# Second layer norm by square root and reciprocal, its mean from two FFN columns, and a one-pass low-rank product for the last two tiles

## What was changed

The row mean of x1 is no longer an ACT pass with an accumulator: two more columns of -1/256 are put behind the 392 FFN columns (set once by small ACT copies), and VectorE copies one PSUM column per tile. The sum of squares moves to one iteration later on ACT. The variance step on VectorE and the `pow` on GpSimd are replaced by a square root on ACT, with its scale and bias, and a reciprocal on VectorE, for tiles 0-1 and 2-3 in pairs and from tile 4 on singly. The table that holds the square root is loaded on ACT in iteration 11. The stores stand alone in GpSimd's queue. For tiles 6 and 7 the turned low-rank rows are copied once in full 32 bit and multiplied by a full 32-bit matrix in one matmul in place of three; that matrix is one more ACT copy from PSUM.

```diff
--- before.py
+++ after.py
@@ -43,11 +43,15 @@
     T = N // P
     C = N // P
     FW = D + GR + G
+    MEAN = FW
+    FWM = FW + 2
     TILE_SHIFT = P.bit_length() - 1
     assert E == 4 and D == 2 * P and GR == P and ctx_w.shape[1:] == (D, D) and w_base.shape == (D, D)
 
 
     EXTRA_AT = 6
+    STD_GROUPS = [(0, 2), (2, 4), (4, 5), (5, 6), (6, 7), (7, 8)]
+    FULL_DELTA = (T - 2, T - 1)
     PASSES = [("main", t) for t in range(EXTRA_AT)] + [("extra", e) for e in range(1, E)] + \
              [("main", t) for t in range(EXTRA_AT, T)]
     NP = len(PASSES)
...
@@ -295,10 +303,12 @@
         hmT_done = sem("hmT_done")
         hmT_hi_done = sem("hmT_hi_done")
         hmT_lo_done = sem("hmT_lo_done")
+        hmT_full_done = sem("hmT_full_done")
+        lora_b_full_done = sem("lora_b_full_done")
         delta_done = sem("delta_done")
         result_done = sem("result_done")
 
-        CONSTS = 17 + E - 1
+        CONSTS = 19 + E - 1
 
         def passes(hi, lo, w_hi, w_lo):
 
...
@@ -434,10 +446,6 @@
                 pool.wait_ge(x1_done, passes_before_ffn(t))
                 pool.tensor_tensor(res[:, t], xs[:, t], bias[:], ALU.add).then_inc(biased, 1)
 
-            def rstd_second(t):
-                pool.wait_ge(var2_done, t + 2)
-                pool.tensor_tensor(rstd2[:, t:t + 2], var2[:, t:t + 2], minus_half[:, 0:2], ALU.pow).then_inc(rstd2_done, 2)
-
             def store(t):
                 pool.wait_ge(result_done, t + 1)
                 pool.indirect_dma_start(out_rows, bass.IndirectOffsetOnAxis(column(row_of, t), 0),
@@ -446,11 +454,6 @@
             for t in range(T):
                 add_bias(t)
             for t in range(T):
-                if t >= STORES_BEHIND:
-                    store(t - STORES_BEHIND)
-                if t % 2 == 0:
-                    rstd_second(t)
-            for t in range(T - STORES_BEHIND, T):
                 store(t)
             pool.wait_ge(rows_out, 16 * T)
 
@@ -471,6 +474,9 @@
             sc.wait_ge(consts_pool, CONSTS)
             sc.activation(neg_ident[:], ident[:], ACT.Copy, scale=-1.0).then_inc(neg_ident_done, 1)
             sc.activation(ident_r[:], ident[:], ACT.Copy).then_inc(ident_r_done, 1)
+            for k in range(KC):
+                sc.activation(ffn_hi[:, k, MEAN:FWM], mean_column[:], ACT.Copy, scale=-1.0 / D).then_inc(mean_columns_done, 1)
+                sc.activation(ffn_lo[:, k, MEAN:FWM], mean_column[:], ACT.Copy, scale=0.0).then_inc(mean_columns_done, 1)
             sc.wait_ge(gates_in, 32)
             sc.activation(gates[:], gates_raw[:], ACT.Tanh).then_inc(gates_done, 1)
             ctx_upper(0)
@@ -492,10 +498,11 @@
 
             def ffn_upper(k):
                 sc.wait_ge(ffn_turned, k + 1)
-                sc.activation(ffn_hi[:, k], ps_ffn[0][:, 0:FW], ACT.Copy).then_inc(ffn_hi_done, 1)
+                sc.activation(ffn_hi[:, k, 0:FW], ps_ffn[0][:, 0:FW], ACT.Copy).then_inc(ffn_hi_done, 1)
 
             def lora_b_upper():
                 sc.wait_ge(lora_b_turned, 1)
+                sc.activation(lora_b_full[:], ps_ffn[0][:, 0:D], ACT.Copy).then_inc(lora_b_full_done, 1)
                 sc.activation(lora_b_hi[:], ps_ffn[0][:, 0:D], ACT.Copy).then_inc(lora_b_hi_done, 1)
 
 
@@ -546,22 +553,27 @@
                 sc.activation(silu[:, p % 2], ps_first[p % 2][:, 0:D], ACT.Silu, scale=column(rstd1, COL[p])).then_inc(silu_done, 1)
 
             def hm_upper(t):
-                upper(t, ps_hmT, P, hmT_hi[:, t % 2], hmT_done, hmT_hi_done, delta_done)
+                if t not in FULL_DELTA:
+                    upper(t, ps_hmT, P, hmT_hi[:, t % 2], hmT_done, hmT_hi_done, delta_done)
+                else:
+                    sc.wait_ge(hmT_done, t + 1)
+                    sc.activation(hmT_full[:, t % 2], ps_hmT[:, 0:P], ACT.Copy).then_inc(hmT_full_done, 1)
 
             def x1_upper(t):
                 upper(t, ps_x1_turned[t % 2], D, two(x1T_hi, t), x1T_done, x1T_hi_done, ffn_done)
 
             def stats2(t):
-                sc.wait_ge(x1_done, passes_before_ffn(t))
                 if t == 0:
                     sc.wait_ge(ffn_mean_done, 4)
                 else:
                     sc.wait_ge(sumsq2_done, t)
-                sc.activation(stat_out[:], xs[:, t], ACT.Identity, scale=-1.0 / D,
-                              accum_out=column(neg_mean2, t)).then_inc(mean2_done, 1)
                 sc.wait_ge(mean2_done, t + 1)
                 sc.activation(stat_out[:], xs[:, t], ACT.Square, bias=column(neg_mean2, t),
                               accum_out=column(sumsq2, t)).then_inc(sumsq2_done, 1)
+
+            def std_second(t, end):
+                sc.wait_ge(sumsq2_done, end)
+                sc.activation(std2[:, t:end], sumsq2[:, t:end], ACT.Sqrt, bias=eps_column[:], scale=1.0 / D).then_inc(std2_done, end - t)
 
             sc.wait_ge(extra_tile_done, 1)
             _, extra_at = nc.values_load_multi_w_load_instructions(
@@ -596,12 +608,16 @@
                 if j == 0:
                     x1_upper(0)
                     x1_upper(1)
-                if a_tile(j):
-                    stats2(j)
+                    sc.preload_act_table_set("sqrt_and_others")
                 if a_tile(j - 2):
                     hm_upper(j - 2)
                 if j >= 1 and a_tile(j + 1):
                     x1_upper(j + 1)
+                if a_tile(j - 1):
+                    stats2(j - 1)
+                    for t, end in STD_GROUPS:
+                        if end == j:
+                            std_second(t, end)
                 for e in EXTRA_COPIED_IN.get(i, ()):
                     extra_x(e)
                 for c in FFN_MEAN_IN.get(i, ()):
@@ -693,7 +709,9 @@
             def turn_hm(t):
                 pe.wait_ge(hm_done, t + 1)
                 if t >= 1:
-                    pe.wait_ge(hmT_lo_done, t)
+                    pe.wait_ge(hmT_lo_done, min(t, FULL_DELTA[0]))
+                    if t > FULL_DELTA[0]:
+                        pe.wait_ge(hmT_full_done, t - FULL_DELTA[0])
                 else:
                     pe.wait_ge(act_done, NP)
                 pe.transpose(ps_hmT[:, 0:P], hm[:, t % 2], ident[:]).then_inc(hmT_done, 1)
@@ -749,6 +767,7 @@
                 if t == 0:
                     pe.wait_ge(ffn_lo_done, KC)
                     pe.wait_ge(lora_b_lo_done, 1)
+                    pe.wait_ge(mean_columns_done, 2 * KC)
                 if t == 1:
                     pe.wait_ge(x1_done, NP - 1)
                 if t == 2:
@@ -759,14 +778,20 @@
                     pe.wait_ge(result_done, t - NB + 1)
                 for k in range(KC):
                     for m, (v, w) in enumerate(passes(x1T_hi[:, t % 2, k], x1T_lo[:, t % 2, k], ffn_hi[:, k], ffn_lo[:, k])):
-                        last = pe.matmul(ps_second[t % NB][:, 0:FW], v, w, start=(k == 0 and m == 0),
+                        last = pe.matmul(ps_second[t % NB][:, 0:FWM], v, w, start=(k == 0 and m == 0),
                                          stop=(k == KC - 1 and m == 2), skip_group_check=True)
                 last.then_inc(ffn_done, 1)
 
             def delta_product(t):
-                pe.wait_ge(hmT_lo_done, t + 1)
-                for m, (v, w) in enumerate(passes(hmT_hi[:, t % 2], hmT_lo[:, t % 2], lora_b_hi[:], lora_b_lo[:])):
-                    last = pe.matmul(ps_second[t % NB][:, 0:D], v, w, start=False, stop=(m == 2), skip_group_check=True)
+                if t in FULL_DELTA:
+                    pe.wait_ge(lora_b_full_done, 1)
+                    pe.wait_ge(hmT_full_done, t - FULL_DELTA[0] + 1)
+                    last = pe.matmul(ps_second[t % NB][:, 0:D], hmT_full[:, t % 2], lora_b_full[:], start=False, stop=True,
+                                     skip_group_check=True)
+                else:
+                    pe.wait_ge(hmT_lo_done, t + 1)
+                    for m, (v, w) in enumerate(passes(hmT_hi[:, t % 2], hmT_lo[:, t % 2], lora_b_hi[:], lora_b_lo[:])):
+                        last = pe.matmul(ps_second[t % NB][:, 0:D], v, w, start=False, stop=(m == 2), skip_group_check=True)
                 last.then_inc(delta_done, 1)
 
             def keep_warm(n):
@@ -943,7 +968,7 @@
 
             def ffn_lower(k):
                 dve.wait_ge(ffn_hi_done, k + 1)
-                dve.tensor_tensor(ffn_lo[:, k], ps_ffn[0][:, 0:FW], ffn_hi[:, k].bitcast(F32), ALU.subtract).then_inc(ffn_lo_done, 1)
+                dve.tensor_tensor(ffn_lo[:, k, 0:FW], ps_ffn[0][:, 0:FW], ffn_hi[:, k, 0:FW].bitcast(F32), ALU.subtract).then_inc(ffn_lo_done, 1)
 
             def lora_b_lower():
                 dve.wait_ge(lora_b_hi_done, 1)
@@ -1005,9 +1030,12 @@
                 dve.wait_ge(ffn_done, t + 1)
                 dve.max(top8[:, t % 2], ps_second[t % NB][:, D + GR:FW]).then_inc(top_done, 1)
 
-            def variance2(t):
-                dve.wait_ge(sumsq2_done, t + 1)
```

(33 more changed lines are left out.)

## The program it belongs to

```
x  = x + tanh(g_xattn) * moe(layernorm(x), ids, ctx)      # silu(x W) * (x W), times W again
h  = layernorm(x)                                         # mean, variance + 1e-5
base   = h @ W_base.T + b_base
expert = argmax(h @ router_W.T)                           # 8 experts
delta  = (h @ A[expert].T) @ Bw[expert].T                 # rank 16
out = x + tanh(g_ffn) * (base + 2 * delta)
```

## Where the time went without the edit

| what | value |
|---|---|
| median of 3 runs | 61.53 us (61.49 to 62.08) |
| profiled execution, own time | 62.13 us |
| profiled execution, span | 60.3 us |
| mean granted TensorE clock | 0.984 |
| PE busy | 49.3 us (82%) |
| DVE busy | 42.1 us (70%) |
| ACT busy | 36.9 us (61%) |
| POOL busy | 37.0 us (61%) |
| window 42 to 49 us: PE, DVE, ACT, POOL busy | 7.00, 6.74, 6.25, 5.25 us |
| window 53 to 57 us: PE, DVE, ACT, POOL busy | 1.28, 1.30, 0.28, 3.10 us |
| window 57 to 60.3 us: any of these | 0.00 us |

### Its profile

One profiled execution on the slowest core, in us unless ns is written; L12 is line 12 of the kernel. 1 busy time (PEld: TensorE's weight loads), 2 busy tenths in 40 slices (PEclk: granted clock), 3 DMA queues, 4 the chain that ended last, 5 costly groups with the idle time before them and its releaser, 6 DMA issues.

```text
span 60.3 us, 1256 instructions
## 1 busy us (share of the span) xinstructions
PE 49.3 (82%) x322; PEld 41.2 (68%) x322; DVE 42.1 (70%) x159; ACT 36.9 (61%) x111; POOL 37.0 (61%) x67
## 2 busy tenths in 40 slices
PE   0995999957998999989999999899999999644000
PEld 0331995326868988979999888799999999432000
DVE  3259593547978999988577878739999999963000
ACT  4331347766988697968967547699988888110000
POOL 5906077776797152993666005997948797887600
PEclk9999999999999999999999999999999999999985
DMA  0369996345032400000000000000002041222220
GB/s 0 14 145 315 376 253 123 90 109 122 27 87 87 92 11 0 0 0 5 0 0 0 11 0 0 5 0 0 0 0 87 0 139 49 90 87 87 87 87 0
DMA packets 4951, 3.90 MB, mean 65 GB/s; under 512 B 2888, under 2 KB 4432, under 8 KB 4944
## 3 DMA queue, kind: packets, MB, share of 16 engines
q0 software_dynamic: 768, 2.10, 11.7%
q1 hardware_dynamic: 3888, 1.72, 11.5%
q10 hardware_dynamic: 288, 0.00, 0.2%
HBM read 2.77 MB, written 1.05 MB: 63 GB/s over the span
## 4 chain that ended last, share of the span: by engine, by line
PE 47%; DMA 13%; DVE 10%; issue 8%; POOL 8%; ACT 6%; ACTq 1%; SPq 1%; DVEq 0%; POOLq 0%
DMA ctx_nat<-in_ctx 7%; PE ps_ffn L762 7%; DMA xs<-in_x,row_of 6%; POOL out_x L443 5%; PE ps_y L720 5%; PE ps_h L720 4%; PE ps_aT L655 4%; PE ps_hmT L720 4%; PE ps_ffn L720 4%; DVE aT_lo L979 2%; PE ps_xT L762 2%; PE ps_aT L622 2%; PE ps_h L762 2%; ACT xc L526 2%; PE ps_y L622 2%
## 5 line engine op out<-in xcount | busy, mean ns | idle before, releaser
L383 POOL DMA_INDIRECT xs<-in_x,row_of x8 | 8.0, 995 | 3.6 <-DVE row_of L901 1.7
L443 POOL DMA_INDIRECT out_x<-res,row_of x8 | 8.1, 1010 | 2.9 <-DVE res L1028 1.7
L435 POOL TENSOR_TENSOR res<-xs,bias 128x256 f32<-128x256 f32 x8 | 5.6, 742 | 4.4 <-DVE xs L1001 4.4
L720 PE MATMUL ps_h<-ctx_hi,xT 128*128 (+1 forms) x24 | 5.7, 300 | 0.3 <-issue 0.2
L955 DVE BATCH_NORM_STATS2 stat<-xs 128x6 f32<-128x256 f32 x8 | 3.4, 422 | 2.4 <-DMA xs<-in_x,row_of 2.4
L526 ACT ACTIVATE xc<-xs,mv 128x256 f32<-128x256 f32 x8 | 4.0, 504 | 1.6 <-DVE mv L959 1.3
L775 PE MATMUL ps_ffn<-warm 128*128 128x512 bf16 x8 | 3.6, 625 | 1.5 <-DVE warm L859 1.5
L720 PE MATMUL ps_hmT<-ctx_hi,xT 128*128 (+1 forms) x20 | 4.8, 300 | 0.0
L720 PEld LDWEIGHTS ps_h<-ctx_hi,xT 128*128 128x128 f32 x24 | 4.1, 189 | 0.7 <-issue 0.7
L979 DVE TENSOR_TENSOR aT_lo<-ps_aT,aT_hi 128x256 fp32r<-128x256 f32 x10 | 4.2, 415 | 0.1
L563 ACT ACTIVATE stat_out<-xs,neg_mean 128x256 f32<-128x256 f32 x8 | 4.1, 510 | 0.3
(11 more groups left out here) (210 smaller groups left out, 181.8 us busy)
## 6 DMA issues: line engine op xcount, KB each, us to landing
ctx_nat<-in_ctx SPq DMA_DIRECT2D x4, 256.0 KB, 4.9
ffn_nat<-in_L_ffn_W_base SPq DMA_DIRECT2D x1, 256.0 KB
ffn_nat<-in_L_ffn_A SPq DMA_DIRECT2D x1, 128.0 KB
bias_raw<-in_L_ffn_b_base SPq DMA_DIRECT2D x1, 128.0 KB, 4.9
lora_b_nat<-in_L_ffn_Bw SPq DMA_DIRECT2D x2, 64.0 KB, 4.7
xs<-in_x,row_of POOLq DMA_INDIRECT x8, 3.2
out_x<-res,row_of POOLq DMA_INDIRECT x8
ids<-in_itok_BxS SPq DMA_DIRECT2D x1, 4.0 KB, 1.6
```

The costliest lines, as they stand in the source:

```text
L383: pool.indirect_dma_start(xs[:, t, :], None, x_rows, bass.IndirectOffsetOnAxis(row_of[:, t:t + 1], 0)).then_inc(rows_in[t], 16)
L435: pool.tensor_tensor(res[:, t], xs[:, t], bias[:], ALU.add).then_inc(biased, 1)
L443: pool.indirect_dma_start(out_rows, bass.IndirectOffsetOnAxis(column(row_of, t), 0), res[:, t, :], None).then_inc(rows_out, 16)
L720: last = pe.matmul(ps, v, w, start=(k == 0 and m == 0), stop=(k == KC - 1 and m == 2))
```

## A guess before measuring

TensorE, then GpSimd's store queue, bound the second half. Without the pow but with a 0.16 us reciprocal, the last store moves from 55.94 to 55.60: 61.53 - 0.34 = 61.19, taken as 61.2 us; range 60.8 to 61.75 us.

## Measured

Faster: a run takes 0.63% less time than it did.

The changed kernel took 61.40 us (median of 20 runs, 61.12 to 62.51) against 61.64 us for the kernel before in the same runs. The ratio is 0.9937, 95% interval 0.9908 to 0.9966, or 0.21 to 0.57 us less; the medians differ by 0.24. The forecast was 61.2 us, a gain of 0.34. The runs of each kernel fall into a shorter and a longer group (61.47 to 61.71 and 61.94 to 62.34 us before, 61.12 to 61.60 and 61.81 to 62.51 after), the changed kernel's are about 0.2 us shorter in both, and the ratio leaves out its two longest runs (62.33 and 62.51) but none of the kernel before.

What follows compares the result with a forecast made beforehand.

Steps and rivals of the forecast that it cites:

- The step that found the queue: GpSimd's stores set the end; the 0.72 us pow of tiles 6 and 7 delays the store of tile 5 at 53.34.
- The reciprocal ahead of the residual: On VectorE just ahead of tile 5's residual, waited for: 0.16 us, putting the store of tile 5 at 53.08, not 52.92.
- The FFN stage: On TensorE, which sets the pace from 42 to 49 us; no delay counted for the residual of tile 5, ending at 52.64.
- the two steps behind it: GpSimd's two stores after that of tile 5: 1.26 us each, putting the last at 55.60 instead of 55.94.
- The low-rank part: Tiles 6 and 7: gains nothing by itself, but without it the residual of tile 7 would hold the store at 55.77.
- The unpriced step: The one 32-bit matmul on TensorE, priced by no row: if about as long as the three, tile 7's residual ends near 54.9.
- The two columns: On TensorE: two columns more on 392 are a half per cent of the FFN product.
- The table load: On ScalarE: costs 1.28 us but stands where the first tile's statistics stood, of about the same length; counted as nothing.
- the mean passes taken from ScalarE: A mean pass per tile leaves ScalarE; off the path, since TensorE sets the pace there.

## Looking back

### Why the prediction was right, and where two of its terms were off

**The main cause.** The change is faster since GpSimd no longer computes the inverse square root of tiles 6 and 7 by pow ahead of the stores of tiles 5 to 7. Times here are from the start of the first FFN product, because the part ahead of it varies from run to run by more than the change is worth. The last store started at 16.60 us before and at 16.47 in the changed kernel. With one idle pow put back at that place, and nothing else changed, it started at 16.88, 0.41 us later, and the kernel was no longer faster (ratio to the kernel before 1.0044, interval 1.0005 to 1.0083; the changed kernel itself has 0.9937).

**The step that found the queue: right.** The prediction said that the stores set the end and that the pow of 0.72 us delayed the store of tile 5. The store of tile 7 follows that of tile 6 by 1.26 us in both kernels, the queue's own rate, so what is gained at tile 5 is kept.

**The reciprocal ahead of the residual: mis-sized.** The prediction put the new reciprocal, directly ahead of the residual of tile 5, at 0.16 us. The trace shows 0.24 us from its start to the start of the residual that waits for it. That is what it added: behind the index search that precedes both, the residual of tile 5 started after 0.08 us in the kernel before and after 0.32 in the changed one, and after 0.08 again with the reciprocals moved to the iteration before. The move brought the end of that residual from 13.66 to 13.38 us and the last store from 16.47 to 16.19. The reciprocal of tile 4 delays its own residual by as much, but by the residual of tile 5 at most 0.03 us of that is left: the search for the expert of tile 7 stands between them, waits for TensorE's last FFN product, and started at 12.57 us with the reciprocal in place and at 12.54 with it moved.

**The FFN stage: put at nothing.** The prediction left the residual of tile 5 where it was but for the reciprocal. It ended 0.36 us later than before (13.66 against 13.30), and the other 0.12 is that search, the MAX8 on VectorE, which started at 12.57 us and not at 12.45, because TensorE's FFN stage grew from 11.09 to 11.20 us.

**What the trace gives for the sum.** Forecast at the store of tile 5: 0.26 us (53.34 to 53.08). Measured there: 0.06 (14.00 to 13.94). The 0.20 between them are the 0.08 us by which the reciprocal was put too small and the 0.12 of the later search. Forecast for the two steps behind it: 0.08 (2.60 to 2.52); measured: 0.07. Together 0.13 us where 0.34 was forecast. The measured medians differ by 0.24 us and the ratio gives 0.39, with an interval from 0.21 to 0.57. So the predicted time was close, but the agreement of 0.34 with 0.39 is better than the terms deserve. What the ratio holds beyond the 0.13 us isn't settled: the part ahead of the first FFN product differs from run to run by more than the whole gain, and nothing shows that the change shortens it. The changed kernel with 392 FFN columns in place of 394 has its last store at 16.41 us, no later, and yet a ratio of 1.0003 (0.997 to 1.0036).

**The low-rank part: right.** The prediction said that it gains nothing by itself, but that without it the residual of tile 7 would hold the last store. Alone on the kernel before, it ended that residual 0.40 us earlier and left the last store where it was (16.59 against 16.60, ratio 1.0005). Taken out of the change, it cost 0.30 us at the last store, more than the forecast 0.17 (55.77 less 55.60 us). VectorE's low part of tile 6 stands behind the residual of tile 5, which came 0.36 us later than before, and with it all that follows down to the residual of tile 7; the forecast had left that one where it was. The unpriced step was the one 32-bit matmul. It shows in the changed kernel as two pieces of work together 0.67 us long:

```profile
53.34 0.67 PE L789 MATMUL ps_h<-lora_b_full,hmT_full 128*128 128x256 f32 x2 [0.46 <-ACT hmT_full L560]
```

The three took 54.34 to 54.97, 0.63 us, so "about as long as the three" held. What is saved is VectorE's low part: from the end of ScalarE's copy to the residual of tile 7 it is 0.85 us (53.20 to 54.05) where it was 1.05 (53.96 to 55.01).

**The two columns: not refuted, and not the whole of the growth.** The FFN stage grew from 11.09 to 11.20 us, and with 392 columns again it took 11.16. The prediction's half per cent would be about 0.05 us. But the four kernels with 394 columns lie between 11.18 and 11.22, so a difference of 0.04 is near what they differ by among themselves, and at least 0.07 us of the growth have no shown cause. The Trainium skill, "VectorE: DVE Perf Modes", section on the TRN2 errata, prices a matmul of N columns at 6 + N cycles (60 at least) of a 2.4 GHz clock: as an estimate 0.8 ns for two columns and 0.04 us for 48 matmuls. The 0.04 us measured has that size, within the spread just named.

**The table load and ScalarE: right for the load, silent on the room.** The load took 1.28 us and ScalarE idled for 0.74 us behind it. The Trainium skill, "ScalarE: Activation LUTs", section "What ACT_TABLE_LOAD costs", gives about 1283 ns for the load, as the trace has it, and about 1380 ns of drain beside it. No drain of that length shows here: the copy before ended at 37.86, the load started at 37.88, and the next copy, released by TensorE, started at 39.90, 2.02 us after the load, where load and drain together would be 2.66. The measurement decides here. The prediction counted the mean passes taken from ScalarE as off the path. They are what makes room for the square roots: with the mean computed on ScalarE again two of its copies held TensorE up, the last FFN product started 0.54 us later, the last store 0.61 us later (17.08), and the ratio was 1.0127 (1.0047 to 1.0207).

### What to carry to other kernels

Before you free a queue from an operation, ask what will hold the work behind it next. Here a pow of 0.72 us left the store queue. With the value that took its place computed directly ahead of its use on VectorE, the last store came 0.13 us earlier than before; with the same instruction one iteration ahead it came 0.41 us earlier (16.19 against 16.60). Parts that gain nothing alone can be what lets another part pay, so undo them one by one as well as doing them alone. And where the front of a kernel varies from run to run by more than the change is worth, count times from an event just ahead of the changed part.

### What was not expected of the hardware

A reciprocal of one column on VectorE took 0.24 us from its start to the start of the next operation where that one waited for its result, and 0.07 where other work stood between. A store issued right behind a pow on GpSimd took 1.04 us and the others 0.96. The same four 128x128 matmuls early in the kernel took 1.06 us in one profiled execution and 0.66 in another at a granted clock of 1.00 in both; no run here tells why.
